# Reordering the first microseconds of a four-layer residual kernel: series, identity, and load queues

## The diff under test

The loads of log_A_real and log_dt go from ScalarE's queue to SyncE's, behind the two index loads and ahead of x's first group. SyncE then waits for W1 to have landed and starts x's groups 1 to 3, and only then waits for the slots. The last four `lora_A` loads go to GpSimd's queue, each with a semaphore of its own. On VectorE the series is completed and W1's identity added before the adapter's index is worked out.

```diff
+        LAP = 4
+        la_in_pool = [sem(f"la_in_pool{i}") for i in range(LAP)]
 # SyncE, behind the loads of cond_bc and slot_bc
+            sp.dma_start(sX[:, 0:N], log_A_real).then_inc(s4_in, 16)
+            sp.dma_start(sX[:, N:N + 1], log_dt.rearrange("(h a) -> h a", a=1)).then_inc(s4_in, 16)
             load_x(0)
+            sp.wait_ge(w1_in, 16)
+            for g in range(1, NG0 // 2):
+                load_x(g)
             sp.wait_ge(slot_in, 16)
             ...
                 for i, reg in enumerate(regs):
+                    if b0 + i >= NB - LAP:
+                        break
             ...
-                    if b0 + i + 1 < NG0:
-                        load_x(b0 + i + 1)
+                    if b0 + i < NG0 // 2:
+                        load_x(NG0 // 2 + b0 + i)
 # GpSimd, behind the gathers of lora_B and ahead of tab_th
+            pool.wait_ge(slot_in, 16)
+            regs = [pool.alloc_register(f"late_slot{i}") for i in range(LAP)]
+            pool.load(regs, slot_bc[0:1, NB - LAP:NB])
+            for i, reg in enumerate(regs):
+                row = pool.snap(reg, min_val=0, max_val=lora_A.shape[0] - 1)
+                pool.dma_start(la_sb[:, NB - LAP + i, :],
+                               lora_A[bass.ds(row, 1)].rearrange("s (p k) r -> p (s k r)", p=P)).then_inc(la_in_pool[i], 16)
 # ScalarE
             act.dma_start(w1_nat[:, :, :], W1.rearrange("(k p) i -> p k i", p=P)).then_inc(w1_in, 16)
-            act.dma_start(sX[:, 0:N], log_A_real).then_inc(s4_in, 16)
-            act.dma_start(sX[:, N:N + 1], log_dt.rearrange("(h a) -> h a", a=1)).then_inc(s4_in, 16)
             ...
             def la_high(j):
-                act.wait_ge(la_in[j], 16 * GA)
+                act.wait_ge(la_in[j], 16 * (GA if j < NGA - 1 else GA - LAP))
+                if j == NGA - 1:
+                    for i in range(LAP):
+                        act.wait_ge(la_in_pool[i], 16)
 # VectorE, behind w0_index
+            dve.wait_ge(s4_in, 16 * 2)
+            exp_reduce(sX[:, :], N + 1, 0, 0)
+            q = exp_series(N + 1, 0)
+            dve.wait_ge(consts, 3)
+            dve.wait_ge(w1_in, 16)
+            add_eye(eye_added1)
             dve.wait_ge(slot_in, 16)
             ... slot_own, slot_sum, lb_index, half_mask, as before
-            dve.wait_ge(s4_in, 16 * 2)
-            exp_reduce(sX[:, :], N + 1, 0, 0)
-            dve.wait_ge(consts, 3)
-            dve.wait_ge(w1_in, 16)
-            add_eye(eye_added1)
-            q = exp_series(N + 1, 0)
             dve.wait_ge(w0_zeroed, 1)
             w0_blocks_of(0, 1)
             w0_blocks_of(1, 3)
```

More of the change, by code:

```diff
@@ L789, in _ @@
                                    ALU.mult, ALU.add).then_inc(w0_index_ready, 1)
[L790 to L797, removed]
             def w0_blocks_of(g0, g1):
@@ L824, in _ @@
             add_eye(eye_added1)
-            q = exp_series(N + 1, 0)
+            dve.wait_ge(slot_in, 16)
+            dve.wait_ge(consts, 2)
+            link(V.tensor_tensor(slot_own[:, :, :], slot_bc[:, :].rearrange("p (g b) -> p g b", g=NGA),
+                                 lora_mask[:, :].unsqueeze(1).to_broadcast([P, NGA, GA]), ALU.mult))
+            link(V.reduce_sum(slot_sum[:, :], slot_own[:, :, :], axis=mybir.AxisListType.X))
+            V.scalar_tensor_tensor(lb_index[:, :], slot_sum[:, :], R * WS / 2.0, lane_mod[:, 1:2].to_broadcast([P, NGA]),
+                                   ALU.mult, ALU.add).then_inc(lb_index_ready, 1)
+            V.tensor_tensor(half_mask[:, :], lora_mask[:, 0:G0], lora_mask[:, G0:GA], ALU.add).then_inc(half_mask_ready, 1)
             dve.wait_ge(w0_zeroed, 1)
```

## What the kernel has to compute

```python
# x: 32 x 32 x 512, fp32
x = x + einsum('bct,bcd->bdt', x, W0[cond])                       # layer 0: 32x32 block per batch
x = x + einsum('bti,oi->bto', x, W1) + b1 + 2 * (x @ lora_A[slot]) @ lora_B[slot]   # layer 1
x = x + x @ W2.T + 2 * gated top-2 adapters(x)                    # layer 2
x = x + causal_conv(x, K)                                         # layer 3
# K = 2 Re sum_n Cs exp(dtA * l),  dt = exp(log_dt),  A = -exp(log_A_real) + 1j * A_imag
```

## The kernel as it stood

| | |
|---|---|
| time, median of 3 runs | 113.04 us (112.98 to 114.37) |
| profiled execution: time / span | 112.99 / 111.3 us |
| busy: PE, DVE, ACT, POOL | 100.9, 76.6, 52.4, 35.3 us |
| issue of W1's load on ScalarE's queue | 0.82 us |
| TensorE's warm-up, start and length / its first transpose of W1 | 1.30, 6.92 / 9.57 us |
| TensorE idle before layer 0's products, for VectorE's weight blocks | 0.9 us |
| SyncE's 25 last issues of lora_A loads: start, length | 15.27, 15.36 us |
| GpSimd idle before its table product at 23.08 us | 2.24 us |

### Its profile

How to read it: one execution, slowest core, us unless ns; L and a number is a source line. 1 busy time by engine, 2 the same in 40 slices (tenths; PEclk the granted TensorE clock), 3 DMA queues, 4 the chain that set the end, 5 groups by cost and what they waited for, 6 DMA issues and landing times.

```text
span 111.3 us, 2965 instructions
## 1 busy us (share of the span) xinstructions
PE 100.9 (91%) x1155; PEld 60.5 (54%) x1155; DVE 76.6 (69%) x211; ACT 52.4 (47%) x93; POOL 35.3 (32%) x68
## 2 busy tenths in 40 slices
PE   5995997999999995999999999899999999999900
PEld 2335464467447674557499565345555556666800
DVE  4138999998999988974976998612070708766850
ACT  0042687599945199998993000344232223333000
POOL 5277787378003923670000000000003030333350
PEclk9999999999999999999999999999999999999996
DMA  0955898952249900000000000028999999999451
GB/s 10 305 187 153 242 285 254 254 149 47 66 150 348 101 3 9 0 0 0 0 6 0 0 6 3 10 57 260 373 354 346 363 348 362 355 367 308 128 143 48
DMA packets 23270, 17.80 MB, mean 160 GB/s; under 512 B 11532, under 2 KB 20128, under 8 KB 23256
## 3 DMA queue, kind: packets, MB, share of 16 engines
q1 hardware_dynamic: 21040, 14.14, 42.3%
q0 software_dynamic: 1088, 2.15, 6.5%
q10 hardware_dynamic: 1128, 1.32, 3.7%
HBM read 15.42 MB, written 2.18 MB: 158 GB/s over the span
## 4 chain that ended last, share of the span: by engine, by line
PE 36%; DVE 35%; ACT 14%; DMA 5%; issue 5%; POOL 1%; POOLq 0%; SPq 0%; DVEq 0%
PE bank L1124 19%; PE bank L1295 11%; DMA slot_bc<-in_itok_B_dram 5%; PE bank L1069 5%; DVE xt L816 4%; DVE w_diag L805 3%; DVE w1t L811 2%; DVE toep L764 2%; DVE lb L879 2%; DVE la L874 2%; ACT x2t L669 2%; DVE w_diag L1014 1%; ACT toep L581 1%; ACT toep L627 1%; DVE top_i L999 1%
## 5 line engine op out<-in xcount | busy, mean ns | idle before, releaser
L537 POOL DMA_DIRECT2D out_dram<-arena x14 | 7.0, 505 | 50.4 <-DVE arena L1046 50.1
L1124 PE MATMUL bank<-w2t,x2t 128*128 128x512 f16 x96 | 22.0, 379 | 0.0
L1124 PE MATMUL bank<-xt,w1t 128*128 128x512 f16 x84 | 19.0, 379 | 1.1 <-DVE x2t L887 1.1
L1124 PEld LDWEIGHTS bank<-w2t,x2t 128*128 128x128 f16 x96 | 9.1, 98 | 10.6 <-ACT x_sb L698 0.3
L1036 DVE TENSOR_TENSOR xt<-bank,xt 128x512 f16<-128x512 f32 x8 | 5.5, 690 | 13.3 <-ACT xt L703 13.3
L1295 PE MATMUL bank<-toep,xt 128*32 128x256 f16 (+3 forms) x408 | 14.4, 292 | 0.0
L1124 PEld LDWEIGHTS bank<-xt,w1t 128*128 128x128 f16 x84 | 7.9, 98 | 10.4 <-DVE x2t L887 1.3
L1295 PEld LDWEIGHTS bank<-toep,xt 128*32 128x32 f16 x408 | 9.6, 97 | 4.7 <-issue 1.2
L703 ACT ACTIVATE xt<-bank 128x512 f16<-128x512 f32 x8 | 4.8, 595 | 11.4 <-PE bank L1069 11.4
L475 POOL DMA_INDIRECT w_blocks<-in_L_cond_weights_dram,w_index x8 | 7.9, 982 | 4.3 <-DVE w_index L788 2.1
L698 ACT ACTIVATE x_sb<-bank 128x512 f32<-128x512 f32 x8 | 4.8, 597 | 8.1 <-PE bank L1124 8.1
(11 more groups left out here) (173 smaller groups left out, 169.0 us busy)
## 6 DMA issues: line engine op xcount, KB each, us to landing
toep<-conv_kernels SPq DMA_DIRECT2D x8, 1024.0 KB, 12.6
x_sb<-in_x_dram SPq DMA_DIRECT2D x8, 256.0 KB, 3.4
arena<-in_L_cond_W_dram ACTq DMA_DIRECT2D x1, 1024.0 KB, 6.3
arena<-in_L_cond_lora_As_dram SPq DMA_DIRECT2D x32, 32.0 KB, 2.2
arena<-in_L_cond_W_dram SPq DMA_DIRECT2D x1, 1024.0 KB, 5.4
out_dram<-arena POOLq DMA_DIRECT2D x14, 64.0 KB, 5.0
out_dram<-arena SPq DMA_DIRECT2D x12, 64.0 KB, 4.4
x_sb<-in_L_cond_A_dram SPq DMA_DIRECT2D x1, 256.0 KB
```

Source lines behind the costliest of these rows:

```text
L537: pool.dma_start(out_head(t, h, 0, T), out_sb[h * NB:(h + 1) * NB, t, :]).then_inc(out_put_pool[t][h - HT // 2], 16)
L1124: last = mm(dst, lhs(a), rhs(b), start=first and i == 0, stop=final and i == n - 1)
```

## Measured

| | before | after |
|---|---|---|
| median of 5 runs | 112.98 us (112.60 to 114.37) | 115.57 us (115.50 to 115.78) |
| profiled execution: time / span | 112.99 / 111.3 us | 115.66 / 114.0 us |

The account below looks back on a forecast made before the run. The prediction took VectorE to bound the start, its row running without a gap from 7.29 us to beyond 38. It added 0.5 us of the identity's delay to 113.04, the rest being off the path: 113.5 us, range 111.7 to 114.5.

Parts of the forecast that it names:

- The pause is not filled: VectorE ahead of the series: log_A_real and log_dt land at 7.6 us behind slot_bc, so its pause grows by 0.3 us.
- The identity's delay: On VectorE, W1's identity starts at 10.0 us in place of 8.82, and TensorE's transposes 1.2 us later with it.
- Half of the delay reaches the end, 0.5 us: TensorE: of 1.2 us perhaps half reaches the end, as the condition's weight blocks held it by 0.9 us anyway.
- The loads off the path: SyncE issues four loads fewer, last adapter group and W2 come 2.5 us earlier; GpSimd's 2.2 us pause holds four loads.
- The way to a gain: Small loads land by 5.2 us, inside VectorE's pause; identity starts near 7.2, time 111.5 us; no chance of its own given.

## Afterwards

### Why the prediction missed

The kernel took 115.57 us in place of 112.98, slower by 2.6; forecast were 113.5, at most 114.5. The main cause is VectorE's new order: W1's identity waits for the whole series, whose data land only at 8.06 us, so it starts at 10.57 in place of 8.82. With the order alone, and all loads as before, the kernel took 114.72 us; with the moved loads alone, 112.95, no change; with the identity put ahead of the series in the changed kernel, 113.45.

The loss has two parts: the delay itself, and the lower clock at which TensorE works behind its longer idle. With 34 in place of 18 warm-up products, which held the clock, the changed kernel took 114.74 us. By the medians the delay is thus worth 1.8 us and the clock 0.8; in the traces, up to VectorE's last addition in the chain of work that ends last, they are worth 1.5 us each. The split is not settled more closely: one execution with the order alone held its clock too, and took 113.76 us, only 0.8 more than the kernel before. Nor is it shown why the order alone fell 0.85 us short of the whole change; the intervals of the two ratios overlap.

- **The pause is not filled: right.** The forecast was that log_A_real and log_dt, queued behind the index loads, would land after them, at 7.6 us, so that the pause grows. log_dt landed at 8.06, and the pause grew from 2.17 to 3.13 us. The landing was underrated by 0.46 us, of which 0.12 is that the first loads were issued 0.12 us later in the span. The move did not bring the data earlier: with the loads left on ScalarE's queue and only VectorE's order changed, log_dt landed at 7.64 us.
- **The identity's delay: right in kind, short in size.** Forecast 10.0 us, measured 10.57.
- **Half of the delay reaches the end, 0.5 us: wrong.** This step took 0.9 us of TensorE's wait for layer 0's weight blocks as room in which the delay would vanish. That number was the idle of the weight loads, which overlap the products: in the kernel before, the transposes ended at 11.77 us and layer 0's products started at 11.81. With a longer warm-up holding the clock, the identity was 1.78 us later than before and layer 1's first product 1.47 us later: 0.31 us vanished, not half. Nor did VectorE's row move by only 0.3 us, as forecast: the weight blocks started at 11.77 in place of 10.98, 0.8 us later. In place of 0.5 us, the delay cost some 1.8 by the medians, 1.5 in the traces.
- **The clock: left out.** The sum took the transposes at their old length. TensorE's idle ahead of them grew from 1.35 to 4.10 us (1.75 by the identity's delay, 1.0 by a warm-up that ended earlier in that execution), the granted clock read 0.50 from 12 to 15 us, and the 16 transposes took 3.42 in place of 2.20 us. VectorE further on waited 1.25 us for ScalarE, whose evictions stand behind the transposes; with the clock held that wait was gone. The Trainium skill, "TensorE: Matmul & The Clock Gate", Part 1, gives the same two levels and has the lower one follow idleness; the trace agrees (1.00 before the pause, 0.50 behind it). With 34 in place of 18 warm-up products the pause was 0.66 us, the clock stayed full, the transposes took 2.20, layer 1 began 1.48 us earlier and the kernel took 114.74 us. The clock is thus worth 1.47 us of the trace up to the chain's last addition, and 0.8 us of the medians; why the last stores gave back some 0.5 us in that trace stays open.
- **The loads off the path: right, with one size off.** Fewer adapter loads on SyncE's queue and four on GpSimd's moved nothing, 112.95 us with the moved loads alone. In the changed kernel W2's load was issued 1.9 us earlier (28.95 in place of 30.81), not 2.5.
- **The way to a gain: its condition was not met.** The forecast named 111.5 us if the data landed early, by 5.2 us. They did not. An early identity alone doesn't gain: taken ahead of the series it started at 7.33 us, and the kernel took 113.45, because layer 0 then waited 1.82 us for the weight blocks behind the series. Loads that land inside the pause were not tried.

### What to carry to other kernels

Before work is moved into an engine's pause, read from the trace when its data land, on the queue that they will use; a pause that ends with one landing is no room for work that waits for a later one. Put what releases another engine ahead of work that only its own engine needs. When a delay lengthens TensorE's idle, price the work behind the idle at the lower clock too, and try a few more warm-up products to see how much of a loss is the clock.

### What the runs showed of the hardware

- The small loads beside W1's 1 MB took nearly as long as W1 itself, on either queue: log_dt 5.7 us on SyncE's in the changed kernel, log_A_real 5.9 on ScalarE's behind W1 in the kernel before, W1 6.0 to 6.3 over the traces. The first small load on SyncE's queue, the condition's index, took 3.2 to 3.6, the second, the slots, 5.9 to 6.0.
- The warm-up of 18 products took 6.92 us in the profile before, 5.79 in the changed kernel's, and 5.38 with the identity first, though nothing in it was changed; so its end, from which the pause counts, lay at 8.22, 7.21 and 6.81 us. In the profile its median product took 634, 420 and 379 ns, while the granted clock read 1.00 throughout all three: here the reading does not tell slow products from fast ones.
- A pause of similar length need not lower the clock. Behind 4.10 us of idle in the changed kernel it read 0.50; with VectorE's order changed alone, the traced execution idled for 3.51 us, kept the full clock and took 113.76 us. Three other executions of that kernel took 114.66 to 115.47 us with mean clocks of 0.971 to 0.985; where their clock fell was not traced.
